# Ten batch tiles of 16, 16, six times 32, 16 and 16 rows in place of nine of 16, seven times 32, and 16

**Profiler page.** How to read it: one execution, slowest core, us unless ns; L and a number is a source line. 1 busy time by engine, 2 the same in 40 slices (tenths; PEclk the granted TensorE clock), 3 DMA queues, 4 the chain that set the end, 5 groups by cost and what they waited for, 6 DMA issues and landing times.

```text
span 362.6 us, 4928 instructions; the slowest of 8 cores (356.9 to 362.6 us)
## 1 busy us (share of the span) xinstructions
PE 322.8 (89%) x1201; PEld 217.2 (60%) x1201; DVE 288.7 (80%) x298; ACT 235.2 (65%) x342; POOL 260.1 (72%) x181
## 2 busy tenths in 40 slices
PE   0047199799999999999999999999999998899997
PEld 0034187566566656665666566566656665568786
DVE  0403388898989999999999999999999997975800
ACT  0420458955986599659956995699479946954711
POOL 3777168799889988998998888696848473853410
PEclk9995579999999999999999999999999999899995
DMA  5876798499489749983995767456731600000000
GB/s 152 250 163 116 156 182 178 73 171 212 84 159 202 155 76 216 179 176 80 214 207 91 155 147 151 98 130 147 146 84 33 142 3 0 2 0 4 0 0 2
DMA packets 23569, 42.89 MB, mean 118 GB/s; under 512 B 15829, under 2 KB 18094, under 8 KB 21698
## 3 DMA queue, kind: packets, MB, share of 16 engines
q1 hardware_dynamic: 19166, 37.51, 51.0%
q10 hardware_dynamic: 1815, 4.40, 4.2%
q0 software_dynamic: 2560, 0.66, 2.4%
HBM read 41.85 MB, written 0.97 MB: 118 GB/s over the span
## 4 chain that ended last, share of the span: by engine, by line
PE 81%; ACT 6%; another core or an unknown queue 4%; issue 3%; DMA 3%; ACTq 1%; POOL 1%; DVE 0%; SPq 0%; DVEq 0%; POOLq 0%
PE bank L722 32%; PE bank L711 29%; PE bank L699 14%; ACT bank L845 3%; PE bank L745 3%; DMA embedding_rows<-in_tables,table_row 2%; PE bank L758 2%; ACT z_hi_pool L823 1%; POOL embedding_rows L471 1%; DMA ids_and_starts<-in_ids_and_starts 1%; ACTq L457 1%; ACT z_hi_own L823 0%; ACT w_hi L405 0%; DMA x_rows<-embedding_rows 0%
## 5 line engine op out<-in xcount | busy, mean ns | idle before, releaser
L389 POOL TENSOR_TENSOR z_lo_pool<-z_pool,z_hi_pool 128x1024 fp32r<-128x1024 f32 (+4 forms) x96 | 181.9, 1901 | 56.0 <-ACT z_hi_pool L823 48.1
L722 PE MATMUL bank<-z_full,w_full 128*128 128x512 f32 (+6 forms) x318 | 133.2, 555 | 0.0
L823 ACT ACTIVATE z_hi_pool<-z_pool 128x1024 fp32r<-128x1024 f32 (+4 forms) x98 | 82.7, 860 | 55.0 <-DVE z_pool L622 52.5
L845 ACT ACTIVATE bank<-bank,biases 32x512 f32<-32x512 f32 (+1 forms) x134 | 80.1, 598 | 31.9 <-PE bank L699 14.4
L471 POOL DMA_INDIRECT embedding_rows<-in_tables,table_row x80 | 77.6, 970 | 26.1 <-issue 12.5
L722 PEld LDWEIGHTS bank<-z_full,w_full 128*128 128x128 f32 (+3 forms) x318 | 60.5, 193 | 45.2 <-issue 40.3
L622 DVE TENSOR_TENSOR z_pool<-x_wide,bank 128x1024 f32<-128x1024 f32 (+2 forms) x90 | 83.6, 953 | 4.0 <-ACT bank L845 2.6
L711 PE MATMUL bank<-z_hi_pool,w_hi 128*128 128x512 f32 (+5 forms) x169 | 72.0, 430 | 3.8 <-ACT z_hi_pool L823 3.5
L622 DVE TENSOR_TENSOR z_full<-x_wide,bank 128x1536 f32<-128x1536 f32 (+5 forms) x45 | 70.6, 1570 | 0.7 <-PE bank L722 0.7
L711 PE MATMUL bank<-z_hi_pool,w_lo 128*128 128x512 f32 (+5 forms) x169 | 62.7, 375 | 0.0
L699 PE MATMUL bank<-z_lo_pool,w_hi 128*128 128x512 f32 (+5 forms) x169 | 60.9, 429 | 0.5 <-POOL z_lo_pool L389 0.3
(11 more groups left out here) (39 smaller groups left out, 162.0 us busy)
## 6 DMA issues: line engine op xcount, KB each, us to landing
x_wide<-x_rows SPq DMA_DIRECT2D x28, 640.0 KB
x_pairs<-x_rows SPq DMA_DIRECT2D x21, 390.0 KB
x_pairs<-x_rows SPq DMA_DIRECT2D x21, 156.0 KB
x_base<-x_rows SPq DMA_DIRECT2D x21, 78.0 KB
embedding_rows<-in_tables,table_row POOLq DMA_INDIRECT x80, 7.1
x_wide<-x_rows SPq DMA_DIRECT2D x4, 320.0 KB
top<-in_Wt SPq DMA_DIRECT2D x2, 512.0 KB
x_pairs<-x_rows SPq DMA_DIRECT2D x5, 195.0 KB
```

Of the source, the lines that this page charges most:

```text
L389: eng.tensor_tensor(lo[r], z_of(kind, n)[r, m, cols], hi[r].bitcast(F32), ALU.subtract).then_inc(lo_made[kind], 1)
L722: ins = nc.tensor.matmul(acc[:, cols], w_of, z_full[r, n % FULL_RING, c - c0, cols], start=(c == 0), stop=(final and c == c1 - 1))
L823: nc.scalar.activation(z_hi[kind][r, n % HI_RING[kind], m, 0:COLS[j]], z_of(kind, n)[r, m, 0:COLS[j]], ACT.Copy).then_inc(hi_made[kind], 1)
L845: nc.scalar.activation(h[q * QUARTER:(q + 1) * QUARTER, cols], acc[src, cols], ACT.Relu, bias=bias[src]).then_inc(done, 1)
```

**Timings so far.**

| | before |
|---|---|
| time, median of 3 (lowest to highest) | 366.15 us (364.98 to 366.72) |
| the profiled execution | 364.21 us |
| its span, slowest core (all cores) | 362.6 us (356.9 to 362.6) |
| TensorE matmuls busy | 322.8 us, 89% |
| VectorE busy | 288.7 us, 80% |
| GpSimd busy | 260.1 us, 72% |
| ScalarE busy | 235.2 us, 65% |
| TensorE's share of the chain that ended last | 81% |

**Task.**

```python
e = jnp.stack([tbl_0[ids[:, 0]], ..., tbl_38[ids[:, 38]]], axis=1)     # 2048 x 39 x 16
h, outs = e, []
for i, S in enumerate([128, 128, 128]):
    Wr = Ws[i].reshape(39, h.shape[1], S)
    out = relu(einsum('bfd,bgd,fgs->bsd', e, h, Wr) + bs[i][None, :, None])
    h, direct = (out[:, :64], out[:, 64:]) if i != 2 else (None, out)
    outs.append(direct)
z = sum(concatenate(outs, axis=1), axis=-1)
h = concatenate([z, dense_ctx], axis=1)
y = relu(relu(h @ W_top1 + b_top1) @ W_top2 + b_top2) @ W_top3
```

**Change tried.** The tuple of tile sizes gets a second half tile at each end and one full tile less. All loops, rings, gathers and the tower's two parts (all tiles but the last, and the last) are derived from it.

```diff
-TILE_ROWS = (FULL_ROWS // 2,) + (FULL_ROWS,) * (ROWS // FULL_ROWS - 1) + (FULL_ROWS // 2,)
+TILE_ROWS = (FULL_ROWS // 2,) * 2 + (FULL_ROWS,) * (ROWS // FULL_ROWS - 2) + (FULL_ROWS // 2,) * 2
 TILES = len(TILE_ROWS)
 LAST = TILES - 1
 FIRST_ROW = [sum(TILE_ROWS[:j]) for j in range(TILES + 1)]
```

**Outcome.** New time over old: 1.011, so slower.

The changed kernel took 368.88 us (median of 17 runs) against 364.98 us for the kernel before on the same chips (17 runs): a ratio of 1.011, 95% interval 1.0087 to 1.0133. It is slower by about 4 us, or 1.1%.

The account below looks back on a forecast made before the run. The prediction took TensorE to bound the kernel from about 50 us on. Its terms summed as 366.15 + 0.5 + 3.5 + 2.4 - 2 = 370.5 us; it predicted 370.2 us, range 366.0 to 374.5.

Parts of the forecast that it names:

- main term: Tile 1: GpSimd issues a full tile's ten gathers beside a half tile's residues, counted as 3.5 us lost.
- TensorE's own work: Whole kernel: the two extra halves hardly add to TensorE's work, well under 1 us, entered as +0.5 us.
- GpSimd in tile 1: Tile 1: tile 4's ten gathers plus halved residues make 22.0 us against TensorE's 17.95; up to 4 us lost, 3.5 counted.
- Hand-over: Between layers behind tiles 0 and 8: a 256-column tile's short layer 0 covers too little; 1.2 us each, 2.4 in all.
- Given back at the start: Tile 0's layer 2: narrower copies for tile 1, and tile 1's smaller data, give 2 us back.

**Why the prediction was right on the time and wrong on the main term.**

I had forecast 370.2 us (366.0 to 374.5), about 4 us above the 366.15 us of before; measured were 368.88 us against 364.98 us, 3.9 us more. That the sum came out so near is luck: the costs were too small by 3.5 us and the gain too small by 3.9 us, and the two errors cancel.

**Main cause.** The 4 us are lost at the end of the kernel, by the extra half tile there: from layer 0 of tile 8 to the tower, TensorE lost 7.3 us above its steady pace (35.8 us for a full tile, 18.2 for a half) where it had lost 3.0 us before. Of this 3.6 us lie in three stages: the last tile's layer 0 (3.0 us at a pace of 2.8), the extra half tile's layer 2, and the last tile's layer 1 (8.57 at 7.7). The layer 2 took 10.17 us for an estimated 7.7 us of matmuls while ScalarE was busy 9.49 us. Beside its seven roundings ScalarE makes eleven copies of a quarter of the partitions there, whatever the tile's width, and one costs 644 ns on 512 columns and 431 ns on 256. With those copies alone narrowed to 16 columns this layer 2 and the layer 1 behind it gave back 1.6 of their 3.3 us. The cause of the rest of the 3.3 us is not shown; VectorE, busy 8.39 of 8.98 us in that run's layer 2, is the nearest candidate. Another 0.75 of the 4.2 us is TensorE's clock, which dipped there on more cores than before; in the traces of five kernels with the same last tiles the dip came on 0 to 7 of the 8 cores, so this part may be chance. At the start the change costs nothing: the half tile there gains 5.9 us and loses 5.2 us.

**TensorE's own work.** I said that it hardly moves, and put 0.5 us. At the pace of the full tiles it is 0.5 us: eight matmuls of 256 columns took 1.73 us against 3.43 us for 512.

**GpSimd in tile 1 (+3.5 us): the step that failed.** I said that a half tile with a full tile's ten gathers gives GpSimd 22.0 us of work against TensorE's 18 us. In layer 1 of tile 1 GpSimd did set the pace, 9.8 us in place of 7.7. But with the five gathers there left out that stage took 8.2 us, and the stretch around it, from tile 0's layer 2 to tile 2's layer 1, shrank by only 0.2 us: the next layer 2 then took 10.8 us, with ScalarE busy 10.39 of them. And half tiles put into the middle of the kernel cost 8.5 us with ten gathers and 7.8 us with none. With the other five moved to tile 2, tile 1's layer 2 kept its 9.4 us. The stages from tile 1's layer 1 to tile 2's layer 1 did lose 3.5 us more than before, the very number I gave, but fewer gathers did not bring them back, so the match is luck too. I had compared one engine's total with TensorE's, where ScalarE's copies stand just behind it in the next stage; taking the surplus off one engine left the other. No run took all ten gathers away from tile 1.

**Hand-over (+1.2 us for each of tiles 0 and 8): right that a short layer 0 costs time behind these tiles, too small and for too narrow a reason.** I had priced only the wait ahead of layer 2, by the idle time of 2.24 us ahead of before's last tile. For tile 8 the short layer 0 itself lost only 0.2 us; the loss is inside layer 2, where the copies run: 2.5 us, and 0.9 us more in the layer 1 behind it. The trace of before already had such a stage: tile 0's layer 2 took 10.19 us on the slowest core with ScalarE busy 9.78. I read it as a loss that narrower copies would cut. After the change it took 11.0 us, with ScalarE busy 10.32 and GpSimd 10.12; no run separates these two there.

**Given back at the start (-2 us): right in direction, too small.** It was 5.9 us, and not from narrower copies. With tile 1 a half tile, tile 0's layer 2 began at 50.3 to 54.3 us in all 40 core traces; with a full tile 1 it began at 57.5 to 62.9 us in all 24. In the means of the cores, 60.9 us before and 52.5 after, and less the 2.5 us that the shorter layer 0 takes off by itself, that is the whole gain. In the trace of before, VectorE waited 5.70 us on one core for tile 1's pairs, and on the four cores of the other die the first copy of layer 0 came 5.7 us later than after the change, which the order of waits in the kernel puts down to a transfer too. Whether the size of tile 1's data or the five gathers fewer ahead of them matters more was not tried.

So the costs were 5.2 us at the start and 4.2 us at the end where I had 5.9 in all, and the gain was 5.9 us where I had 2.

**What to carry to other kernels.**

Before cutting a tile, count for each engine the instructions that a tile has whatever its width, and compare each short stage with every engine, not the tile with the one that looks fullest: here GpSimd in one stage was too slow for a half tile, ScalarE was full in the next, and relieving the first moved the loss to the second. In this kernel a half tile gave time back only at the start, where the engines waited for transfers, and there it just paid for itself; in the middle of the full pipeline the same cut cost 8 us. A loss that the trace of before shows at the small tile it has is a better price for the next one than a sum of busy times.

**What the hardware showed unexpectedly.**

A stall of about 2 us beside a half tile can cost 1.5 us more through TensorE's clock, and on some cores only. Before the change, the layer 2 of tile 7, behind the same stall, ran like this on core 0 and on core 7; the first row is core 0's:

```profile
306.63:323.28 16.65, 15.60 (x52) 9.68 (x53) 15.21 (x17) 14.32 (x23) 11.73 (x6) 1.00 0.00 1
```

```profile
303.80:322.00 18.20, 17.15 (x53) 10.69 (x54) 15.43 (x18) 14.35 (x23) 12.67 (x7) 0.91 0.00 1
```

Same work, same stall, 18.20 us with a granted clock of 0.91 in the mean (part of the stretch at 1.2 GHz in place of 2.4) against 16.65 us at 1.00. Before the change 2 of the 8 cores had the dip there, after it 6 of 8, which makes 0.75 us of the 4.2 us lost at the end in the mean of the cores. But the number changes from trace to trace: in the other four kernels with the same last three tiles, the dip came on 7, 4, 0 and 5 cores, behind the same layer 0 of 4.09 us. So the traces don't show that the change brings it about. In the Trainium skill, "TensorE: Matmul & The Clock Gate", section "Part 1: The HAM clock gate (the "warmup" mystery)", the clock follows how busy TensorE has been; the dips stand behind its idle time here too, and why they come on some cores and not on others no run here shows.
